# Another order of SyncE's DMA issues in the main loop: the tile of v first, weights, x and the result spread over the steps

**Profile.** The page is one execution under the profiler, slowest core; times in us unless marked ns, Lnnn a source line. Parts: engine busy times, 40 slices in busy tenths (PEclk is TensorE's granted clock), DMA queues, the critical chain, the costliest instruction groups (busy, mean ns, idle before and its releaser), DMA issues.

```text
span 1567.5 us, 17736 instructions
## 1 busy us (share of the span) xinstructions
PE 1239.7 (79%) x6144; PEld 815.3 (52%) x6144; DVE 1163.6 (74%) x2488; ACT 580.3 (37%) x1198; POOL 269.9 (17%) x152
## 2 busy tenths in 40 slices
PE   6657689778978799688988799788987894569365
PEld 5535447455655557454665557554564543345242
DVE  4579978578867879678878889578877877584243
ACT  1201211473226611473226621463116620472073
POOL 3111002230123111230122111230113100220000
PEclk9879789899988999999988999799998997699689
DMA  7635578627593477726593477726693467524500
GB/s 286 157 68 175 128 152 137 208 68 142 166 213 105 110 182 130 229 64 132 173 214 109 115 171 139 225 64 129 181 192 130 105 154 144 148 48 114 76 18 14
DMA packets 59193, 216.11 MB, mean 138 GB/s; under 512 B 9312, under 2 KB 23904, under 8 KB 46560
## 3 DMA queue, kind: packets, MB, share of 16 engines
q1 hardware_dynamic: 59104, 214.98, 56.2%
HBM read 195.03 MB, written 19.92 MB: 137 GB/s over the span
## 4 chain that ended last, share of the span: by engine, by line
PE 33%; DVE 19%; issue 18%; DMA 15%; SPq 5%; ACT 5%; POOL 5%; POOLq 0%; DVEq 0%
DMA AB<-v_scratch 11%; PE ps L1119 11%; PE ps L1126 8%; DVE AB L860 7%; PE ps L1276 4%; DMA x_in_t<-in_x 3%; PE ps L1302 3%; POOL AB L478 3%; DVE SM L914 2%; DVE AB L873 2%; ACT PT L623 2%; SPq L323 2%; PE ps L1161 1%; PE ps L1245 1%; POOL X L469 1%
## 5 line engine op out<-in xcount | busy, mean ns | idle before, releaser
L860 DVE TENSOR_TENSOR_SCAN AB<-wT,s,AB 128x255 f32<-128x255 f32 x512 | 361.4, 767 | 80.1 <-POOL AB L478 78.1
L914 DVE CUSTOM_DVE_ANT_0 SM<-ps,mask_t 128x256 f32<-128x256 f32 x512 | 185.2, 419 | 124.9 <-PE ps L1263 124.6
L1119 PE MATMUL ps<-X,ring 128*128 128x256 f32 x1024 | 256.9, 411 | 6.0 <-POOL X L469 6.0
L1119 PEld LDWEIGHTS ps<-X,ring 128*128 128x128 f32 x1024 | 209.2, 208 | 56.6 <-issue 17.7
L612 ACT ACTIVATE SM<-SM,nmax 128x256 f32<-128x256 f32 x512 | 217.6, 498 | 51.3 <-DVE nmax L914 51.1
L1276 PE MATMUL ps<-ident,SM 128*128 128x128 f32 x1024 | 152.5, 297 | 96.4 <-ACT PT L623 62.3
L1276 PEld LDWEIGHTS ps<-ident,SM 128*128 128x128 f32 x1024 | 124.6, 153 | 150.6 <-ACT SM L612 84.1
L1126 PE MATMUL ps<-ring,SM 128*128 128x512 f32 x384 | 182.9, 630 | 19.5 <-DVE SM L991 18.3
L469 POOL TENSOR_TENSOR X<-X,xnT_t 128x1024 f32<-128x1024 f32 x40 | 97.3, 2432 | 451.4 <-DVE X L802 451.4
L478 POOL TENSOR_TENSOR AB<-AB,kT 128x1020 f32<-128x1020 f32 x49 | 115.6, 2359 | 338.4 <-DVE AB L873 170.6
L1263 PE MATMUL ps<-K,Q 128*128 128x512 f32 x256 | 113.6, 512 | 68.7 <-issue 50.0
(11 more groups left out here) (119 smaller groups left out, 1302.1 us busy)
## 6 DMA issues: line engine op xcount, KB each, us to landing
AB<-v_scratch SPq DMA_DIRECT2D x128, 512.0 KB
Q<-q_scratch SPq DMA_DIRECT2D x64, 256.0 KB, 10.7
x_in_t<-in_x SPq DMA_DIRECT2D x16, 512.0 KB, 16.1
ring<-in_WkT SPq DMA_DIRECT2D x8, 1024.0 KB, 10.6
ring<-in_WrT SPq DMA_DIRECT2D x8, 1024.0 KB, 10.4
ring<-in_WgT SPq DMA_DIRECT2D x8, 1024.0 KB, 18.2
ring<-in_WoT SPq DMA_DIRECT2D x8, 1024.0 KB, 21.5
ring<-in_fWkT SPq DMA_DIRECT2D x8, 1024.0 KB, 4.9
```

The costliest lines, as they stand in the source:

```text
L860: ins = vv.tensor_tensor_scan(state, wT[b % 2][:, c, 0:T - 1], state, s0[:, b % 2, c, q * DH + k:q * DH + k + 1], ALU.mult, ALU.add)
L914: ins = vv.tensor_tensor_reduce(out=SM[:, (j + 1) % 2, h, :], in0=sps, in1=mask[:, j // KVH, :], scale=-1.0, scalar=3.0e38, op0=ALU.add, o ...
L1119: ins = mm(out[:, c, :], w[:, k, c * P:(c + 1) * P], x[:, k, :], start=(k == 0), stop=(k == C - 1))
```

**Timings so far.**

| What | Value |
|---|---|
| median of 3 runs (lowest to highest) | 1567.72 us (1563.62 to 1571.6) |
| the profiled execution, its time and span | 1569.68 us, 1567.5 us |
| busy: PE, DVE, ACT, POOL | 79%, 74%, 37%, 17% of the span |
| mean rate of the DMA over the span | 138 GB/s |
| chain that ended last, by engine | PE 33%, DVE 19%, issue 18%, DMA 15%, SPq 5%, ACT 5%, POOL 5% |
| its largest line | DMA AB<-v_scratch, 11% |
| loads of AB from v_scratch | 128 of 512 KB |
| loads of one weight | 1024 KB |
| loads of x | 16 of 512 KB |

**Task.**

```python
# layer 0, cut
xxx = tanh((xn + sx * maa_x) @ maa_w1) ... @ maa_w2      # token-shift mixing
x5  = xn + sx * (maa_stack + xxx)
w = exp(-exp(time_decay + tanh(x5[1] @ decay_w1) @ decay_w2))
r, k, v = x5[3] @ Wr.T, x5[0] @ Wk.T, x5[2] @ Wv.T
g = silu(x5[4] @ Wg.T)
def step(s, rkvw):
    a = k_t[:, :, :, None] * v_t[:, :, None, :]
    out = einsum('bhk,bhkd->bhd', r_t, u * a + s)
    return (a + w_t[:, :, :, None] * s, out)
att = groupnorm(outs)
x = x + att * g @ Wo.T
rr = sigmoid(xr @ ffn_Wr.T); kk = square(relu(xk @ ffn_Wk.T))
x = x + rr * (kk @ ffn_Wv.T)
# layer 1, cut
q, k, v = x @ Wq + bq, ctx @ Wk + bk, ctx @ Wv + bv
attn = softmax(q k^T / 4 + mask);  out = (attn v) @ Wo + bo
x = layernorm(out + x) * gamma + beta
```

**Modification.** In the loop, the load of the next tile (`following`) is the first thing in every step instead of the last. The load of WgT for the next pass moves from the end of a pass to step 2, the second load of x from the start of the pass to step 5, WoT from step 0 to 3, Wo1 from step 1 to 4, fWkT from step 5 to 6, and the store of the result from step 3 to 2. The store of v to DRAM stays in step 1, now behind that step's tile. No other engine's program changes.

```diff
             for b in range(B):
                 a, n, m = b - 1, b + 1 if b + 1 < B else None, b + 2 if b + 2 < B else None
-                x_again(b)
                 if m is not None:
                     prev_of(m)
                 for i in range(STEPS):
-                    if n is not None:
-                        if i == 0:
-                            freed("WvT", n)
-                        if i == 1:
-                            values_out(n)
-                            freed("WkT", n)
-                        if i == 5:
-                            freed("WrT", n)
+                    following(b, K0 + i)
+                    if i == 1 and n is not None:
+                        values_out(n)
+                    if i == 2 and b > 0:
+                        freed("Wq", b - 1)
+                    if i == 3 and n is not None:
+                        freed("WvT", n)
+                    if i == 4 and n is not None:
+                        freed("WkT", n)
+                    if i == 5:
+                        x_again(b)
+                    if i == 6 and n is not None:
+                        freed("WrT", n)
+                    if i == 2 and b >= 2:
+                        result_out(b - 2)
                     if i == 8:
                         context_in(b, n)
-                    if i == 3 and b >= 2:
-                        result_out(b - 2)
-                    following(b, K0 + i)
                 if n is not None:
                     freed("WgT", n)
                     following(n, 0)
@@
                 queries_out(b)
                 queries_in(b)
-                freed("Wq", b)
+            freed("Wq", B - 1)
             result_out(B - 2)
             result_out(B - 1)
```

**After the run.** Faster: a run takes 2.8% less time than it did.

The changed kernel takes 1527.3 us (median of 4 runs, 1520.32 to 1531.83) against 1569.66 us (4 runs, 1563.62 to 1577.86): the ratio is 0.9718, with a 95% interval of 0.968 to 0.9755. Forecast were 1504 us, within 1488 to 1535. The direction and the range held; of the 64 us of gain, 42 came.

The account below looks back on a forecast made before the run. The prediction took the tile chain to be bound by the DMA queue where the change acts: 7 passes x 9.8 us = 69 us, less some 5 us, so 1567.7 - 64 = 1504 us, 8 times in 10 between 1488 and 1535.

Parts of the forecast that it names:

- what binds the stretch: Near 617 us in a pass: the DMA queue binds the chain, and VectorE idles 11.35 us before scanning unit 8.
- it lies on the path: In those 20 us VectorE is busy 8.5 us, TensorE 10.2, ScalarE 6.3; nothing else bounds the stretch.
- the queue serves in order: At unit 8's tile: with in-order service it lands earlier by the 2.5 MB no longer ahead, 9.8 us.
- the rate: For the 2.5 MB ahead of unit 8's tile: 266 GB/s, giving 9.8 us a pass.
- More if the rate is lower: At unit 8's tile: it lands earlier by more than 9.8 us if the queue runs below 266 GB/s.
- the number of passes: Seven passes with attention beside the scan gain 9.8 us each, 69 us, less some 5 us.
- Nearly all of the 11 us goes: VectorE's wait before unit 8's scan, about 11 us in nearly every one of seven passes, almost disappears.
- The other side: Steps 2 to 4: moved megabytes delay next tiles about 4 us each, 12 us a pass, 1580 us; slower: 0.02.

**Why the prediction was right, and where its sum was off.**

**Main cause.** In each of six passes 2.5 MB (the weights WgT and WoT, and x) stood in SyncE's DMA queue ahead of the first tile of v that the loop loads, that of unit 8. With these loads spread over later steps, the tile was used 20.3 us after its issue instead of 26.3 (in the pass near 600 us), and VectorE's wait before the scan of unit 8 fell from 10.5 to 4.6 us in six passes. Its whole wait for GpSimd's products fell by 38.3 us; the kernel became 42.4 us faster by the medians. With the loads spread and the tile of v put back to the end of its step the kernel took 1528.8 us, like the changed kernel's 1527.3. With the tile first and the loads at their old places it took 1560.2 us. So the spreading is the gain, and putting the tile first alone brings 0.6%, by the one load (WoT) that it passes. No run moved WgT, x and WoT without the other loads; that it is these three rests on the wait in the trace.

**Right: what binds the stretch, and that it lies on the path.** The forecast read 11.35 us of idle VectorE, a GpSimd waiting for a DMA, and all engines half idle at once. In the first six passes the wait before unit 8's scan fell by 35 us together, and the passes became 38 us shorter. Most of the gain is this wait. It isn't all of it: in the kernels with the tile of v last and with the stores of v later the wait was the same, and the six passes were another 7 and 10 us shorter. Where these come from is open.

**Right: the queue serves in order.** The forecast let the tile land earlier by what no longer stands ahead of it. With all 2.5 MB ahead of the tile VectorE waited 10.5 us, with 1.5 MB 8.7 us, with none 4.6 us. Moving the four stores of v, issued just behind the tile, two steps later changed nothing (40.5 us of wait against 39.8; 1531.7 us). The Trainium skill, page "DMA: Bandwidth & Descriptors", section "Queues, rings and completion order", says that on each DMA engine the descriptors of a ring are consumed in ring order; these runs agree.

**Mis-sized: the rate.** The forecast took 2.5 MB at 266 GB/s, the mean from 632 to 652 us, and got 9.8 us a pass. Measured are 5.8 us of wait, as a mean of six passes. Windows of the kernel before (length, busy time by engine, granted clock, DMA share, GB/s) show how much the rate varies:

```profile
621.00:626.00 5.00, 5.00 (x29) 3.76 (x28) 5.00 (x5) 1.11 (x2) 2.55 (x1) 1.00 0.97 115
...
631.00:636.00 5.00, 3.88 (x20) 2.32 (x21) 3.57 (x18) 1.36 (x2) 0.48 (x1) 1.00 1.03 420
```

```profile
610.00:630.00 20.00, 19.70 (x106) 15.62 (x105) 19.10 (x21) 2.86 (x6) 5.42 (x3) 1.00 1.01 140
630.00:637.00 7.00, 4.88 (x24) 3.21 (x25) 4.57 (x18) 2.36 (x5) 1.48 (x1) 1.00 0.98 380
```

The trace gives bytes by window and not by transfer, but the landings place them: WgT lands 18.2 us after its issue, at 633.6 us, and WoT 20.8 us after its own, at 637.6. The 7 us at 380 GB/s are 2.66 MB, as many bytes as the three loads have. So these took about 7 us in this pass, in which unit 8's product started 7.3 us earlier after the change and VectorE's wait fell by 7.1; the other five passes gave 5.1 to 6.0. Three quarters of the forecast's window lie behind 637 us, when the three loads were through. "More if the rate is lower", the forecast's reserve, pointed the wrong way: the weights and x, which left the queue, are the fast traffic, and the slow traffic, the loads of Q with about 140 GB/s before 630 us, stayed ahead of the tile. With 1 MB of the 2 MB of Q left out the tile was there in time.

**Mis-sized: the number of passes.** The forecast multiplied by seven, and took off some 5 us for the last pass and for TensorE's work together, less than one pass. The last pass gained nothing: its tile wait fell from 6.6 to 4.5 us, but it is bound by Q. There VectorE waited 9.2 us before and 9.4 after for the first scores; with half of the loads of Q left out this fell to 1.3 us, and the pass from 153.8 to 144.9 us. Six passes at 5.8 us are 35 us, of the 42.4 by which the kernel became faster.

**Not asked: what a full removal is worth.** "Nearly all of the 11 us goes" assumed nothing else close behind. When the remaining 4.6 us were taken away too, by leaving out half of the loads of Q, passes two to six became only 0.7 us shorter on average (170.6 against 171.3), which is within the scatter between kernels. About 2.1 us of each went into a small VectorE subtraction that now coincided with GpSimd's product and took 2.3 us instead of 0.2, and 2.2 us into a longer wait for scores that TensorE issues behind a projection. In this order of the engines' work the forecast 9.8 us a pass would hardly have come either, even had the tile been that early.

**The other side did not happen.** The forecast's counter-argument was that each megabyte moved to steps 2 to 4 would delay the next tile and cost 12 us a pass. In the kernel with the loads spread and the tile last in its step, the tiles behind the moved loads did come late (GpSimd waited for them 19 times instead of 7), but VectorE's wait stayed 39.8 us: those tiles have slack, unit 8's had none.

**What to carry to other kernels.**

In an ordered DMA queue, look for the first transfer that a waiting engine needs and count what stands ahead of it; loads whose consumers come much later can go behind it, and which of them is first within a step matters little. Price the bytes ahead by the rate at which that kind of transfer runs, not by a mean over mixed traffic. Before you multiply a wait by the number of passes, ask in each of them what would end next, and what will run side by side that did not before: here 4.6 us of visible wait were worth at most 0.7, and half of what was lost shows as longer work and not as a wait.

**What the runs showed of the hardware.**

- DMA engines with a busy share of 0.97 and 1.03 moved 115 and 420 GB/s in two 5 us stretches, 10 us apart in the kernel before, so their busy share says nothing of the rate.
- A small VectorE instruction can take as long as the GpSimd instruction beside it. In the kernel with half of Q left out, the subtraction on 128x64 elements took 2.32 us in the five passes in which it started 0.1 us behind a GpSimd product of 2.34 us, and 0.23 us in the other three.
- After a pause of TensorE its granted clock was low. In the changed kernel's third pass it was busy 2.07 of 5 us, and in the next 5 us the granted clock was 0.50, that is the 1.2 GHz level; the r projection there took 6.21 us instead of 3.72 (windows, then timeline). With half of Q left out it was busy 2.14 of 5 us, and the next 5 us again had 0.50.

```profile
627.00:632.00 5.00, 2.07 (x10) 1.23 (x10) 4.89 (x20) 2.81 (x7) 2.36 (x1) 0.93 0.66 182
632.00:637.00 5.00, 4.96 (x17) 3.44 (x18) 3.70 (x5) 1.73 (x5) 1.05 (x1) 0.50 0.73 229
```

```profile
633.05 6.21 PE L1122 MATMUL ps<-X,ring 128*128 128x256 f32 x16
...
663.67 3.72 PE L1122 MATMUL ps<-X,ring 128*128 128x256 f32 x16
```

VectorE's wait for scores behind it was 4.60 us. In the kernel before, such a slowed projection appeared twice in four of the six passes, in the changed one once in each. All matmuls of this line together took 7.6 us less (256.9 and 249.3 us), of TensorE's 18.6 us less of busy time. That this is part of the gain was not tested by itself.
